# Filler products in fp32, the weights' rounding moved to GpSimd, and the output norm's root moved to ScalarE

### What does this kernel compute?

```python
h = rmsnorm(layernorm(layernorm(x), ln1_g, ln1_b), rms_in_w)
q, k, v = (silu(causal_conv(h @ W)) for W in (Wq, Wk, Wv))     # q, k to unit length
g = -exp(A_log) * softplus(h @ Wa + dt_bias); beta = sigmoid(h @ Wb)
# for each token:
S = S * exp(g_t); delta = (v_t - k_t @ S) * beta_t
S = S + outer(k_t, delta); o_t = q_t @ S
# then
o = rmsnorm(o, o_norm_w) * silu(h @ Wg)
x1 = layernorm(x) + o @ Wo
x2 = x + gelu(layernorm(x1, ln2_g, ln2_b) @ W2 + b2) + x1
y = layernorm(x2)
def fp4(x):                       # blocks of 16 along the last axis
    scale = max(max(abs(x)) / 6, 1e-12)
    return nearest(GRID, abs(x / scale)) * sign(x) * scale     # GRID: 0 .5 1 1.5 2 3 4 6
out = x2 + fp4(silu(fp4(y) @ fp4(w_gate).T) * (fp4(y) @ fp4(w_up).T)) @ fp4(w_down).T
```

### What was edited?

Fillers in fp32 are added at five places in TensorE's program, two more stand at its start (`KEEP["first"]`), and those ahead of the `yq` transposes change from bf16 to fp32. The weights' rounding loses its VectorE parts: one VectorE maximum (`w_max`) stands ahead of the state steps, and the addition and the subtraction are GpSimd's. ScalarE takes the weights' absolute value ahead of the first growth copy. The rounded weights are transposed right behind the output products, into other banks. The power -1/2 of the output norm, which GpSimd took in two halves, becomes a ScalarE square root, a VectorE reciprocal and one correction step. Declarations of tiles and semaphores are cut from the diff.

```diff
--- before.py
+++ after.py
@@ -50,7 +50,7 @@
 
 SOFTPLUS = (5.50358094e-04, 10.13883097, 43.73341739, -6.16973863, 41.54714912)
 
-KEEP = {"first": 2, "y": 10, "h": 36}
+KEEP = {"first": 4, "h": 36}
 JUNK = 256
 FRONT_JUNK = 512
 
...
@@ -412,12 +412,13 @@
                 pool.tensor_tensor(gw[:, t, :, :], gate[:, t, :, :],
                                    gate_in["o_norm_w"].unsqueeze(1).to_broadcast([P, H, VD]), ALU.mult).then_inc(gw_ready, 1)
 
-            for k in range(2):
-                heads = slice(2 * k, 2 * k + 2)
-                pool.wait_ge(mo_ready, k + 1)
-                power(f_o[:, :, heads], ms_o[:, :, heads], minus_half[:, 0:2 * NT].rearrange("p (t h) -> p t h", t=NT)).then_inc(fo_ready, 1)
+            pool.wait_ge(wmax_ready, 1)
+            pool.tensor_tensor(w_big[:, :], w_max[:, :], w_xs[:, :], ALU.add).then_inc(wbig_ready, 1)
+            pool.wait_ge(wbig_ready, 1)
+            pool.tensor_tensor(w_r[:, :], w_max[:, :], w_big[:, :], ALU.subtract).then_inc(wr_ready, 1)
             pool.wait_ge(wr_ready, 1)
             pool.tensor_tensor(by_block(w_q[:, :, :].rearrange("p c k -> p (c k)")), by_block(w_r[:, :]), spread(w_scale[:, :], BLOCK), ALU.mult).then_inc(wq_ready, 1)
+
 
             pool.wait_ge(var2_ready, 1)
             power(r_2[:, :], var_2[:, :], minus_half[:, 0:NT]).then_inc(r2_ready, 1)
@@ -498,15 +499,15 @@
             for t in range(NT):
                 act.wait_ge(wk_mm, t + 1)
                 act.activation(wk[:, t, :, :].rearrange("p h e -> p (h e)"), bank[:, 4 + t, 0:H * (VD + KD)], ACT.Copy).then_inc(wk_ready, 1)
+            act.wait_ge(wxs_ready, 1)
+            act.activation(w_abs[:, :], w_xs[:, :], ACT.Abs, scale=LIFT).then_inc(wabs_ready, 1)
             act.wait_ge(grow_mm, 1)
             act.activation(grow[:, 0:CT, :], bank[:, 4:8, 0:VD], ACT.Copy).then_inc(grow_ready, 1)
 
-            act.wait_ge(wxs_ready, 1)
-            act.activation(w_abs[:, :], w_xs[:, :], ACT.Abs, scale=LIFT).then_inc(wabs_ready, 1)
             act.wait_ge(grow_mm, 2)
             act.wait_ge(qeff_ready, NT)
             act.activation(grow[:, CT:, :], bank[:, 0:CT, NT * 2 * C:NT * 2 * C + VD], ACT.Copy).then_inc(grow_ready, 1)
-            act.activation(spare[:, 2:3], idle[:, 0:1], ACT.Gelu)
+            act.activation(spare[:, 2:3], idle[:, 0:1], ACT.Sqrt)
             act.wait_ge(o_mm, 1)
             act.activation(osq[:, 0:2, :, :], bank[:, 0:2, 0:NT * VD].rearrange("p h (t v) -> p h t v", t=NT), ACT.Square).then_inc(osq_half, 1)
             act.wait_ge(gated_half, 1)
@@ -514,11 +515,19 @@
             for k in (1, 0):
                 act.wait_ge(og_mm, 2 - k)
                 act.activation(ogT[:, k, :, :].rearrange("p t k -> p (t k)"), bank[:, 5 - k, 0:NT * P], ACT.Copy).then_inc(ogT_ready, 1)
+            act.wait_ge(mo_ready, 1)
+            act.activation(col(sd_o), col(ms_o), ACT.Sqrt).then_inc(sd_ready, 1)
+            act.activation(spare[:, 4:5], idle[:, 0:1], ACT.Gelu)
             act.wait_ge(w2_mm, 1)
             act.activation(w2c_cb[:, :, :].rearrange("p k f -> p (k f)"), bank[:, 5, 0:2 * D], ACT.Copy).then_inc(w2c_ready, 1)
+            for j in range(2):
+                act.wait_ge(wt_mm, j + 1)
+                act.activation(wgu[:, j, :], bank[:, 2 + j, 0:FFN], ACT.Copy).then_inc(wt_ready, 1)
+            act.wait_ge(wt_mm, 3)
+            act.activation(wdn[:, :, :].rearrange("p c f -> p (c f)"), bank[:, 4, 0:FPAD], ACT.Copy).then_inc(wt_ready, 1)
             for t in range(NT):
                 act.wait_ge(x1_mm, t + 1)
-                act.activation(x1T[:, t, :], bank[:, 2 + t, 0:P], ACT.Copy).then_inc(x1T_ready, 1)
+                act.activation(x1T[:, t, :], bank[:, 6 + t, 0:P], ACT.Copy).then_inc(x1T_ready, 1)
 
             for t in range(NT):
                 act.wait_ge(ub_ready, t + 1)
@@ -531,14 +540,9 @@
             for t in range(NT):
                 act.wait_ge(y_ready, t + 1)
                 act.activation(ysq[:, t, :], y[:, t, :], ACT.Square, accum_out=ssq_y[:, t:t + 1]).then_inc(ysq_ready, 1)
-            for j in range(2):
-                act.wait_ge(wt_mm, j + 1)
-                act.activation(wgu[:, j, :], bank[:, 6 + j, 0:FFN], ACT.Copy).then_inc(wt_ready, 1)
             for t in range(NT):
                 act.wait_ge(y_mm, t + 1)
                 act.activation(yT[:, t, :], bank[:, t, 0:P], ACT.Copy).then_inc(yT_ready, 1)
-            act.wait_ge(wt_mm, 3)
-            act.activation(wdn[:, :, :].rearrange("p c f -> p (c f)"), bank[:, 4, 0:FPAD], ACT.Copy).then_inc(wt_ready, 1)
             act.wait_ge(r3_ready, 1)
             for t in range(NT):
                 act.wait_ge(gate_mm, t + 1)
@@ -607,11 +611,13 @@
             values(0).then_inc(v_mm, 1)
             values(1).then_inc(v_mm, 1)
             gates(1).then_inc(gates_mm, 1)
+            keep_warm_wide(1, 3, FRONT_JUNK)
             pe.wait_ge(e_ab_ready, 2)
             pe.wait_ge(adiag_ready, 1)
             mm(bank[:, 4, 0:NT * H * C], chunk_ones[:, :], a_diag[:, :, :, :].rearrange("p t h i -> p (t h i)"), start=True, stop=True)
             mm(bank[:, 4, NT * H * C:NT * H * C + NT * H], chunk_first[:, :], col(a_dec), start=True, stop=True).then_inc(a_mm, 1)
 
+            keep_warm_wide(1, 3, 256)
             pe.wait_ge(ksq_ready, 1)
             pe.wait_ge(q_conv, 1)
             for i in range(NT):
@@ -632,10 +638,11 @@
             for t in range(NT):
                 last = nc.tensor.transpose(bank[:, 4, t * P:(t + 1) * P], kq[:, 0, t * P:(t + 1) * P], ident)
             last.then_inc(ktok_mm, 1)
+            pe.wait_ge(ssk_taken, 1)
+            keep_warm_wide(1, 7, FRONT_JUNK)
 
             pe.wait_ge(taps_v_ready, CONV)
             pe.wait_ge(gate_ready, 1)
-            pe.wait_ge(ssk_taken, 1)
             for t in range(NT):
                 pe.wait_ge(n_ready, t + 1)
                 on_blocks(t, half(t, "b", 2 * C), n_low, nl).then_inc(n2_mm, 1)
@@ -670,6 +677,8 @@
                 pe.wait_ge(y2_ready, t + 1)
                 on_blocks(t, half(t, "b"), g4_low, y2_up).then_inc(u_mm, 1)
 
+            keep_warm_wide(1, 2, FRONT_JUNK)
+            keep_warm_wide(1, 2, 128)
             pe.wait_ge(rhs_ready, 1 + NT)
             for t in range(NT):
                 pe.wait_ge(u_inv_ready, t + 1)
@@ -698,6 +707,7 @@
             pe.wait_ge(wk_ready, 1)
             keys_across(0).then_inc(p_mm, 1)
             pe.wait_ge(wk_ready, NT)
+            keep_warm_wide(1, 6, FRONT_JUNK)
             growth(0, bank[:, 4:8, :]).then_inc(grow_mm, 1)
             pe.wait_ge(p_ready, 1)
             pe.wait_ge(qeff_ready, 1)
@@ -777,25 +787,29 @@
             mm(bank[:, 5, 0:D], centre[:, :], w2g[:, :], start=True, stop=True)
             mm(bank[:, 5, D:2 * D], first["cols"][:, LN2_B:LN2_B + 1].to_broadcast([P, P]), w2[:, :], start=True, stop=False)
             mm(bank[:, 5, D:2 * D], ident, gate_in["b2"], start=False, stop=True).then_inc(w2_mm, 1)
-            for t in range(NT):
-                pe.wait_ge(x1_ready, t + 1)
-                nc.tensor.transpose(bank[:, 2 + t, 0:P], x1[:, t, :], ident).then_inc(x1_mm, 1)
-            for t in range(NT):
-                pe.wait_ge(x1T_ready, t + 1)
-                pe.wait_ge(w2c_ready, 1)
-                mm(bank[:, 4 + t, 0:D], x1T[:, t, :], w2c, start=True, stop=True).then_inc(u2_mm, 1)
-
             def turn_weight(j, b):
                 for c in range(WCH):
                     last = nc.tensor.transpose(bank[:, b, c * P:(c + 1) * P], w_q[:, j * WCH + c, :], ident)
                 last.then_inc(wt_mm, 1)
 
             pe.wait_ge(wq_ready, 1)
-            turn_weight(0, 6)
-            turn_weight(1, 7)
-            pe.wait_ge(ub_ready, NT)
-            turn_weight(2, 4)
-            keep_warm(KEEP["y"], 0, FRONT_JUNK)
+            for j in range(3):
+                turn_weight(j, 2 + j)
+            for t in range(NT):
+                pe.wait_ge(x1_ready, t + 1)
+                nc.tensor.transpose(bank[:, 6 + t, 0:P], x1[:, t, :], ident).then_inc(x1_mm, 1)
+            for t in range(NT):
+                pe.wait_ge(x1T_ready, t + 1)
+                pe.wait_ge(w2c_ready, 1)
+                pe.wait_ge(wt_ready, 3)
+                mm(bank[:, 4 + t, 0:D], x1T[:, t, :], w2c, start=True, stop=True).then_inc(u2_mm, 1)
+
+            keep_warm_wide(2, 0, FRONT_JUNK)
+            pe.wait_ge(y_ready, 1)
+            keep_warm_wide(1, 0, FRONT_JUNK)
+            pe.wait_ge(y_scaled, 1)
+            keep_warm_wide(1, 0, FRONT_JUNK)
+            keep_warm_wide(1, 0, 256)
             for t in range(NT):
                 pe.wait_ge(yq_ready, t + 1)
                 nc.tensor.transpose(bank[:, t, 0:P], yq[:, t, :], ident).then_inc(y_mm, 1)
@@ -1016,6 +1030,8 @@
             v.wait_ge(geye_ready, 1)
             transitions(0)
             transitions(1)
+            v.wait_ge(wabs_ready, 1)
+            ts(w_max[:, :], w_abs[:, :], LEAST, None, ALU.max).then_inc(wmax_ready, 1)
```

(50 more changed lines are left out.)

### What does the profiler show before the change?

How to read it: one execution, slowest core, us unless ns; L and a number is a source line. 1 busy time by engine, 2 the same in 40 slices (tenths; PEclk the granted TensorE clock), 3 DMA queues, 4 the chain that set the end, 5 groups by cost and what they waited for, 6 DMA issues and landing times.

```text
span 65.6 us, 2193 instructions; the slowest of 8 cores (62.8 to 65.6 us)
## 1 busy us (share of the span) xinstructions
PE 50.3 (77%) x907; PEld 36.6 (56%) x907; DVE 44.3 (68%) x172; ACT 27.4 (42%) x72; POOL 22.9 (35%) x36
## 2 busy tenths in 40 slices
PE   0995999999638689667549996998887399994650
PEld 0522588779337376546228973984552166881640
DVE  4559634997899899862314559979779708999230
ACT  5305002599990408122718306204196973052300
POOL 5040810000739997829900000997400170000000
PEclk9999999999999999999996555557999999999999
DMA  0959860000000000000000000000000000000011
GB/s 0 193 102 284 234 262 0 5 0 0 0 0 10 0 10 0 10 0 10 0 5 10 0 10 0 0 0 0 0 0 0 0 0 10 5 0 0 0 36 44
DMA packets 1306, 2.03 MB, mean 31 GB/s; under 512 B 144, under 2 KB 1168, under 8 KB 1296
## 3 DMA queue, kind: packets, MB, share of 16 engines
q1 hardware_dynamic: 1296, 1.89, 11.1%
HBM read 1.76 MB, written 0.13 MB: 29 GB/s over the span
## 4 chain that ended last, share of the span: by engine, by line
PE 40%; DVE 29%; POOL 8%; issue 8%; DMA 6%; ACT 4%; SPq 1%; DVEq 0%; ACTq 0%; POOLq 0%
DMA ln_rows_sb<-ln_rows 6%; PE bank L562 5%; PE bank L573 4%; POOL v_sum L381 4%; PE bank L772 3%; DVE x L1057 3%; PE bank L710 3%; PE bank L727 3%; PE bank L599 2%; PE bank L817 2%; POOL v_acc L383 2%; PE bank L602 2%; DVE hh L1161 2%; DVE h_r L1106 2%; DVE hq L1109 2%
## 5 line engine op out<-in xcount | busy, mean ns | idle before, releaser
L573 PE MATMUL bank<-idle_wide 128*128 128x512 f32 (+2 forms) x8 | 6.3, 941 | 2.4 <-DVE idle L826 1.7
L568 PE MATMUL bank<-idle 128*128 128x256 bf16 (+1 forms) x46 | 6.4, 296 | 0.0
L573 PEld LDWEIGHTS bank<-idle_wide 128*128 128x128 f32 x8 | 2.4, 324 | 5.6 <-DVE h L850 2.2
L359 POOL TENSOR_TENSOR f_o<-ms_o,minus_half 128x4 f32<-128x4 f32 x2 | 2.6, 1308 | 8.2 <-DVE ms_o L1043 8.2
L568 PEld LDWEIGHTS bank<-idle 128*128 128x128 bf16 x46 | 4.5, 98 | 1.6 <-issue 0.2
L359 POOL TENSOR_TENSOR sc_klen<-sc_n2k,plus_half 128x8 f32<-128x8 f32 x1 | 1.6, 1636 | 8.3 <-DVE sc_n2k L929 8.3
L1024 DVE TENSOR_TENSOR state<-grow,bank 128x64 f32<-128x64 f32 x6 | 1.3, 221 | 3.7 <-PE bank L710 3.7
L359 POOL TENSOR_TENSOR r<-var,minus_half 128x2 f32<-128x2 f32 x2 | 1.4, 716 | 6.0 <-DVE var L1153 5.1
L407 POOL TENSOR_TENSOR w_xs<-late_sb,w_inv 128x1152 f32<-128x1152 f32 x1 | 2.2, 2151 | 1.5 <-DVE w_inv L1005 1.5
L562 PE MATMUL bank<-nl,n_low 32*32 32x64 f32 x64 | 1.3, 217 | 1.8 <-DVE n_low L948 1.8
L1161 DVE SCALAR_TENSOR_TENSOR hh<-bank,r,sg 128x352 f32<-128x352 f32 x2 | 1.2, 580 | 2.2 <-ACT sg L545 2.2
(11 more groups left out here) (240 smaller groups left out, 151.0 us busy)
## 6 DMA issues: line engine op xcount, KB each, us to landing
late_sb<-late SPq DMA_DIRECT2D x1, 768.0 KB, 6.8
gate_sb<-gate SPq DMA_DIRECT2D x1, 224.0 KB, 5.0
ln_rows_sb<-ln_rows SPq DMA_DIRECT2D x1, 192.0 KB, 3.8
first_sb<-first SPq DMA_DIRECT2D x1, 151.0 KB, 3.9
const_sb<-const SPq DMA_DIRECT2D x1, 130.0 KB, 4.5
x_sb<-x SPq DMA_DIRECT2D x1, 128.0 KB, 2.4
value_sb<-value SPq DMA_DIRECT2D x1, 128.0 KB, 5.0
out<-out_sb SPq DMA_DIRECT2D x2, 64.0 KB, 1.6
```

Of the source, the lines that this page charges most:

```text
L359: return pool.tensor_tensor(out, base, exponent, ALU.pow)
L568: mm(bank[:, b, 512 - size:], idle[:, 0:P], idle[:, 0:size], start=True, stop=True)
L573: mm(bank[:, b, 512 - size:], idle_wide[:, 0:P], idle_wide[:, 0:size], start=True, stop=True)
```

### What were the times without the change?

| | |
|---|---|
| time, median of 2 | 67.55 us (67.24 to 67.86) |
| the profiled execution's own time | 67.37 us |
| its span on the slowest core | 65.6 us |
| spans of the 8 cores | 62.8 to 65.6 us |
| mean granted TensorE clock by core | 0.842 to 0.922 |
| busy: TensorE, weight loads, VectorE, ScalarE, GpSimd | 50.3, 36.6, 44.3, 27.4, 22.9 us |
| chain that ended last | PE 40%, DVE 29%, POOL 8%, issue 8%, DMA 6%, ACT 4% |

### Did it help?

The kernel now needs 2.8% more time.

The changed kernel took 69.60 us (median of 11 runs, 68.14 to 70.85) beside 68.13 us for the kernel before in the same jobs (10 runs). The ratio is 1.0285, with a 95% interval of 1.018 to 1.0389: about 1.9 us slower, clear of noise, though the interval does not say whether by more than 2%. This ratio, like the others given with an interval, rests on the executions in which neither die was disturbed (here 68.47, 68.57 and 68.96 us); medians here, and those of the experiments, are of all executions, and their difference is 1.5 us.

The account below looks back on a forecast made before the run. It took a chain through all engines, TensorE the largest share, as the bound. Terms 0.5 − 1.2 + 1.8 − 1.1 − 1.5 − 0.9 gave −2.4 us, cut by 0.8 to −1.6: 65.9 us, range 64.4 to 68.0.

Parts of the forecast that it names:

- The clock will mostly hold: TensorE's lower clock, about nine microseconds in recurrence and output products, mostly goes; 0.8 us taken off for a core still dipping.
- The 1.09 us without instructions will pass inside the later start: Time in which TensorE had nothing to issue; expected to vanish within the later start, counted as about -1.1 us.
- Fillers at the front cost 1.2 us on a core that ran at speed; the profiled core gets its slow front back: Two more fillers ahead of the first transposes: 1.2 us later than core 0, 0.5 than the profiled core, which regains 1.2.
- The middle fillers add 1.8 us: About 0.9 ahead of the products with the inverse, about 0.9 ahead of the growth products with ScalarE's absolute value.
- The recurrence, the readout and the rounding give 1.5 us back: At full clock within-chunk groups of 0.85 us take half, the readout shrinks, rounding leaves VectorE: 1.5 us gained.
- The norm gives 0.9 us back: Output products halve, and a root with four small VectorE steps replaces powers of 1.3 us each: 0.9 us gained.
- The way to the other side: Clock falls all the same, fillers take twice as long, the front's 1.2 us stays on every core: 69.3 us; slower 0.14.

### Why was the prediction wrong?

The forecast was 65.9 us, 1.6 us faster; the kernel became about 1.9 us slower.

**The main cause.** It is the fillers. With all the front and middle fillers taken out again and the rest of the change kept, the kernel had a ratio of 1.0044 (0.997 to 1.012) to the kernel before, beside 1.0285 with them. The kernel before with nothing but these fillers added took 68.79 us beside 66.95 us: 1.027, where the same kind of medians give 1.022 for the whole change. That run has no interval, and its one execution that can be set beside those behind the 1.0285 took 67.77 us, 1.015 of the kernel before; so the fillers by themselves cost between 1.0 and 1.8 us, and it is not shown that they make the whole loss without the rest. In the kernel before they do not slow the mean core (64.24 beside 64.26 us). They split the cores: 19 of 56 spans above 66 us, beside 8 of 88, and others down to 61.2 us. In the three executions of the changed kernel behind the 1.0285, 7 of 24 spans exceed 66 us; in the three without the fillers behind the 1.0044 none of 24 does (65.4 us at most). The time is that of the slowest of eight, and all 13 executions of the changed kernel whose cores are known had at least one span above 66 us. In the changed kernel the mean core is slower as well: 65.64 us, beside 64.43 without the fillers. Taken out alone, neither the two front fillers (68.94 us, ratio 1.0345 to the kernel before) nor the middle ones (68.77 us, 1.0322) brought the time back. And beside the fillers the rest of the change has a price: cores with a mean clock of 0.996 or more took 63.8 us in the changed kernel and 62.6 in the kernel with the fillers alone.

**The sum, on the slowest core.** From the profiles of both kernels, us:

| stretch of the slowest core | before | after | forecast of the difference | measured |
|---|---|---|---|---|
| to the start of the decay scan | 15.70 | 14.95 | -0.7 | -0.75 |
| to the end of the first state addition | 18.23 | 20.56 | +0.7 | +2.33 |
| to the first gated product | 5.47 | 5.86 | -1.5 | +0.39 |
| to the statistics of `x1` | 5.93 | 5.92 | -0.9 | -0.01 |
| to the start of the last output addition | 17.99 | 18.56 | 0 | +0.57 |

The forecast's parts add up to -2.4 us, the measured ones to +2.5, as the spans do (65.6 and 68.1 us).

**"The clock will mostly hold."** This step missed. The change lifted the mean granted clock from 0.87 to 0.95, and 48 of 104 core executions had 0.96 or more, with a mean span of 64.4 us. The other 56 averaged 66.7 us. On the slowest core the clock stood at its lower level for 10.2 us, from about 37.5 to 47.8, as long as on the slowest core before. What the mean gained lies largely elsewhere: before, seven of the eight cores had a lower stretch between 13.5 and 23.5 us as well, and with the fillers only one core had one ahead of 30 us. The forecast took 0.8 us off for such a core; the profiled one ended 3.8 us behind its neighbour.

**"The 1.09 us without instructions will pass inside the later start."** This step missed, and it stands ahead of the fall of the clock. Before the change, that stall stood on every core at one place, the first state step, at 1.1 to 1.7 us. With the fillers it left that place on every core; on four it is gone from the chain, and on the others it returned up to four times, 2.91 us in all on the slowest core: two in the small products of and with the inverse, one in the key products ahead of the recurrence, one inside the recurrence. Each stands behind the same record on every core that has it. The places go with a count of instructions: two fillers more at the front alone, four records, moved the stall by four records. Where it falls on products that everything waits for, VectorE, ScalarE and GpSimd stand too. In the kernel with the fillers alone TensorE was busy for 1.1 of 3 us around such a stall on one slow core, and the clock fell about two microseconds later. In the profiles of the changed kernel and of the kernel with the fillers alone all six cores above 66 us have a stall of 0.39 us or more in the key products right ahead of the first state step, and of the ten others one has (0.41 us). That the stalls make the clock fall is read from this order, in profiles; no run took the stalls away and kept the rest, and three cores without one stood at the lower level for 3.4 us as well. Why one core has them and another not, with the same program, stays open. The page counts ten packets on its two instruction queues, and the Trainium skill's "CRC Debugging", section "Comparing the Two Runs", calls queue 14 that of the instruction-refill DMAs; no run here ties a packet to a stall.

**"Fillers at the front cost 1.2 us on a core that ran at speed; the profiled core gets its slow front back."** This held in the main. The first transposes started at 8.7 to 9.1 us on five cores and near 8.0 on three, beside 7.5 to 8.5 before (0.8 later in the mean); taking the two fillers out of the changed kernel lowered the mean core span by 1.27 us. And the slowest core reached the decay scan 0.75 us earlier than before, where the sum has 0.7. But taking the two fillers out lowered the time only from 69.60 to 68.94 us, as the slowest cores are slow for another reason.

**"The middle fillers add 1.8 us."** This term was too large. On a core of the kernel with the fillers alone whose chain has no stall, the stretch from the decay scan to the end of the first state addition took 17.65 us; on the slowest core before, at the full clock there as well, it took 18.23, of which 1.86 were stalls (1.09 and another of 0.77 ahead of it). By these numbers the fillers added about 1.3 us (an estimate). The stalls of the slowest core, not the fillers' own time, made the 2.3 us of this stretch. The change put something else into it that the sum had at nothing: VectorE's maximum over the weights, ahead of the first state addition, took 0.67 us of the slowest core's chain.

**"The recurrence, the readout and the rounding give 1.5 us back."** It held only where the clock did. From the end of the first state addition to that of the last, the one core with neither a stall nor a lower clock in it took 3.5 us, beside 4.5 to 5.0 before; four others took 4.4 to 4.6, and the three slow ones 5.1 to 5.4.

**"The norm gives 0.9 us back."** On the slowest core it gave nothing: from the first gated product to the statistics of `x1` 5.92 us, beside 5.93 before, with its output products at the lower clock both times. On the five faster cores the step had the wrong sign, 5.8 to 7.0 us, beside 5.4 on a core before at the full clock there. The addition for the mean square, 128x8 elements, took 0.7 to 1.9 us on them instead of 0.17, ending when GpSimd's product over 128x1152 elements ended. With that product held back it took 0.17 us on every core, and a core at the full clock went through the stretch in 5.2 us: the new root is worth 0.2 us there, not 0.9. The Trainium skill's "SBUF — State Buffer", section "Who interferes with whom", says that a VectorE instruction with two SBUF inputs contends with a GpSimd instruction that reads SBUF, and that the ports they share are an exclusive lock; the trace agrees (ends at 40.51 and 40.48 us). The slowest core reached that addition after GpSimd was done, so this did not make the time.

**Behind the norm the sum has nothing**, and the slowest core lost 0.6 us there: the rounded weights are now turned ahead of the `x1` transposes, and ScalarE's copies of them (0.46 and 0.38 us on the chain) stand ahead of its copy of the transposed `x1`.

**The way to the other side** that the forecast named, a clock that falls all the same with the front's cost kept, was put at 69.3 us; 69.6 was measured. It was given 14%. That the two numbers are close is in part luck: in it the fillers take twice as long, and on the slowest core the middle ones took what they took elsewhere (1.28 and 1.12 us, beside 1.28 and 1.13 on its neighbour); the stalls made the time in their place. One sign was in sight: the profile before had a stall of over 1 us on all eight cores at a fixed place in TensorE's program, and the change adds instructions ahead of it.

### What carries over to other kernels?

Judge filler products by the slowest core over many executions and by the spread of the spans, not by a core that keeps its clock: in the kernel before they made the best cores faster and the mean core equal, and the time 1.0 to 1.8 us longer. Where a profile shows an engine standing with "issue" at one place on all cores, expect added instructions to move that stall, as here; look at what it can land on, and do not count it as time that a later start absorbs. Before work is moved to GpSimd, look at which VectorE instructions with two SBUF operands fall into its long instructions.

### What did the runs show of the hardware?

- TensorE's stalls with nothing to issue (0.4 to 2.0 us) keep their places when instructions are counted: from behind the seventh to behind the third record of a step on all cores after four more records ahead of it, and from behind the 11th to behind the 15th after four fewer. With the same program some cores have none and others four, each behind the same records.
- On one core, after a stretch with TensorE busy for 1.1 of 3 us, the granted clock fell to 0.50 and stayed there for over ten microseconds, although TensorE was busy for 1.4 to 2.0 of every 2 us in them.
- A VectorE addition on 128x8 elements took from 0.17 to 1.93 us, by where it fell in a GpSimd product of 2.15 us. A 128x8 product of the gate's decay did the same in both kernels: 0.15 us where it fell at the end of GpSimd's sum, 0.52 where that had half a microsecond to run.
